# A third expert split into high and low parts, with the low parts subtracted earlier

## The chip, the cores and the metric

One Trainium2 chip, all 8 cores, one program. Each core works on 256 of the 2,048 tokens and holds every weight; nothing is exchanged. The metric is the device time in microseconds of the slowest core; the median of three runs of the kernel before is 61.79 us.

## The reference, cut to what matters

One adaLN block on x[2, 1024, 128]. After an attention over groups of 4 tokens it normalises again and runs 8 experts of width 512 on every token:

```python
h = _layernorm(x) * (1 + cb) + sb
router_probs = softmax(h @ w_router); gate_weights = softmax(h @ w_gating / 0.1)
g = einsum('bsh,ehf->ebsf', h, w_gate); u = einsum('bsh,ehf->ebsf', h, w_up)
expert_out = einsum('ebsf,efh->ebsh', silu(g) * u, w_down)
cw = router_probs * gate_weights; cw = cw / (sum(cw) + 1e-9)
x = x + gb * einsum('ebsh,bse->bsh', expert_out, cw)
```

All inputs and outputs are float32.

## The kernel before

All is written out by hand per engine, with semaphores; each engine takes its instructions in program order. A core computes in transposed form: 128 features on the partitions, 256 tokens along the free axis.

**Order of the work.** SP (lines 266 to 279) loads x, the attention weights, `late`, and then the 8 experts one after the other into `w_raw` (768 KB each). TensorE (PE) starts with dummy multiplications on a zero tile (`warm`, line 442, counts in `WARM`, line 62), computes the attention, and then the second norm: two transposes of x1 (line 622), `WARM["x2"]` = 3 dummies (line 624), the transpose of each normalised tile (line 628) with `WARM["h2"]` = 2 dummies between them. ScalarE (ACT) turns the first tile into `h2` (line 413), VectorE (DVE) the second (line 838).

**The expert phase** (lines 631 to 658) runs over 16 pairs p, two per expert: a pair is 256 of an expert's 512 hidden columns. Per pair there are the gate product g, the up product u, and three pairs later (`LAG` = 3) the down product e. Pair 0 is followed by the router's logits (line 505). Each product has two chunks of 128 columns.

- Experts 0, 1 and 2 (`FIRST_SPLIT` = 3) are multiplied in float32 as they are (`exact`, line 457; a matmul leaves two records).
- From expert 3 on, each weight is split into a rounded high part `w_hi` and a rest `w_lo`, both fp32r, and a product is three fp32r matmuls (`three`, line 461): lo times hi, hi times hi, hi times lo. The moving operand is split alike: `h2_hi` on ACT (line 432), `h2_lo` on DVE (line 859), and per pair `act_hi` on ACT (`high`, line 362) and `act_lo` on DVE (`low`, line 754).
- `SPLITS` (line 88) lists the splits: three weight blocks of 128x512 per expert, two for expert 7: 14 in all. ACT writes `w_hi[i]` (line 359) when the expert has landed, as many by pair as `HI_AT` (line 60) says. POOL writes `w_lo[i]` = `w_raw` - `w_hi[i]` (line 253) in the loop of line 336. Ahead of that loop it waits for `cw_ready` and `h2_lo_ready` (lines 334 and 335).
- `up_split` (line 475) waits before the first split pair for `h2_lo_ready` (line 478), and at each expert's first pair for its low weights. `u_free` lets PE overwrite the up bank when `act_lo` of two pairs earlier is done.

**DVE's queue in the first pairs** (lines 842 to 859): `route_args` (softmax arguments from the logits), `times(0)` (silu(g) times u), three steps of a polynomial for the exponential, `times(1)`, the other four steps, `times(2)`, `route_weights` (9 operations, the last of which sets `cw_ready`), `h2_lo`, `times(3)`. All intermediate values (`e_arg`, `e_int`, `e_frac`, `e_pow`, `e_out`, `cw`, `cw_a`, `cw_b`) lie in SBUF. `then` waits on the operation before it.

**ACT's queue in the first pairs:** h2's first tile, silu(0), splits up to 2, silu(1), splits up to 4, `h2_hi`, silu(2), splits up to 7, silu(3), and so on.

**POOL's further work:** `add` puts an expert's weighted part into the sum (after the splits in `ADD_AT`), and one product for the last expert's weighted input at split `WEIGH_AT`. In pairs 4 to 8 PE also transposes the routing weights and spreads them over the partitions (`PE_AT`, lines 640 to 657).

Of the kernel before, what the change touches and what calls it, by code (L numbers as in the profile page):

```python
# [12 lines left out]

# [2 lines left out]

# [7 lines left out]
I32 = mybir.dt.int32  # L26
ACT = mybir.ActivationFunctionType
AX = mybir.AxisListType
# [13 lines left out]
ORDER = 6  # L42
# [13 lines left out]
RING = 4  # L56
SPREAD = 10

FIRST_SPLIT = 3
HI_AT = {0: 2, 1: 4, 2: 7, 3: 10, 4: 12, 5: 13, 6: 14}  # L60

WARM = {"start": 8, "h": 2, "k": 1, "x1": 1, "x2": 3, "h2": 2}

PE_AT = {"cwT": 4, "cwB": 5}

WEIGH_AT = 11
ADD_AT = {5: 0, 8: 1, 11: 2}

TAKE = LAG + 2

# [1 line left out]
def adaln_block(nc, xs, mod_a, attn_qk, attn_v, late, experts, out_t):  # L72

    P = 128
    D = mod_a.shape[0]
    TILES = 2
    N = TILES * D
    E, F = experts.shape[0], experts.shape[2] // 3
# [8 lines left out]
    GROUPS = 2 * TILES  # L87
# [4 lines left out]
    with ExitStack() as ctx:  # L92
        def sb(name, shape, dt=F32):
            return ctx.enter_context(nc.sbuf_tensor(name, shape, dt))
# [56 lines left out]

        r_peak = sb("r_peak", [P, GROUPS])
        r_total = sb("r_total", [P, GROUPS])
        e_arg = sb("e_arg", [P, GROUPS * E])
        e_int = sb("e_int", [P, GROUPS * E])
        e_frac = sb("e_frac", [P, GROUPS * E])
        e_pow = sb("e_pow", [P, GROUPS * E], I32)
        e_out = sb("e_out", [P, GROUPS * E])
        cw = sb("cw", [P, TILES, E])
        cw_a = sb("cw_a", [P, TILES])  # L160
        cw_b = sb("cw_b", [P, TILES])
        cw_parts = sb("cw_parts", [P, TILES, 2 * E], F32R)
        cwT = sb("cwT", [P, N], F32R)
        cwB = sb("cwB", [P, E, N])
# [23 lines left out]
        proj_ps = e_ps  # L188
        x1T_ps = e_ps[0][:, N:2 * N]
        x2T_ps, logits_ps = (m_ps[0], g_ps[1]), m_ps[1]  # L190


        x_in, mod_a_in, attn_qk_in, attn_v_in, late_in = sem("x_in"), sem("mod_a_in"), sem("attn_qk_in"), sem("attn_v_in"), sem("late_in")
# [30 lines left out]
        def tile(t):  # L224
            return slice(t * P, (t + 1) * P)
# [55 lines left out]
        @block.gpsimd  # L281
        def _(pool):
            def rstd_of(rows, ready):

                pool.wait_ge(var_ready, ready)
                pool.tensor_tensor(rstd[:, rows], var_eps[:, rows], minus_half[:, rows], ALU.pow).then_inc(rstd_ready, 1)  # L286

            links = [0]

            def then(ins):  # L290

                links[0] += 1
                ins.then_inc(pool_link, 1)
                pool.wait_ge(pool_link, links[0])

            def gate(i):

                raw, sign, size = raw_mods[:, i:i + 1], gate_sign[:, i:i + 1], gate_abs[:, i:i + 1]
                then(pool.tensor_scalar(sign, raw, 0.0, 2.0, ALU.is_ge, ALU.mult))
                then(pool.tensor_scalar(sign, sign, -1.0, None, ALU.add))  # L300
                then(pool.tensor_tensor(size, sign, raw, ALU.mult))
                then(pool.tensor_scalar(size, size, MIN_GATE, None, ALU.max))
                return pool.tensor_tensor(gates[:, i:i + 1], size, sign, ALU.mult)

            pool.memset(minus_half[:, :], -0.5)
            then(pool.memset(ident[:, :], 0.0))
            pool.affine_select(out=ident[:, :], in_=ident[:, :], compare_op=ALU.not_equal, fill=1.0, base=0,
                               pattern=[[-1, P]], channel_multiplier=1).then_inc(ident_set, 1)
            pool.memset(zero_one[:, 0:1], 0.0)
            pool.memset(zero_one[:, 1:2], 1.0).then_inc(small_set, 1)  # L310
            then(pool.memset(head_of[:, :], 1.0))
            then(pool.affine_select(out=head_of[:, :], in_=head_of[:, :], compare_op=ALU.is_ge, fill=0.0, base=0,
                                    pattern=[[-HD, HEADS], [0, SPREAD]], channel_multiplier=1))
            pool.affine_select(out=head_of[:, :], in_=head_of[:, :], compare_op=ALU.is_ge, fill=0.0, base=HD - 1,
                               pattern=[[HD, HEADS], [0, SPREAD]], channel_multiplier=-1).then_inc(head_set, 1)
            then(pool.memset(pick[:, :, :], 0.0))
            rstd_of(slice(0, TILES), 1)
            pool.wait_ge(xn_ready, TILES)
            then(pool.affine_select(out=pick[:, :, :], in_=pick[:, :, :], compare_op=ALU.not_equal, fill=1.0, base=0,
                                    pattern=[[-1, E], [0, P]], channel_multiplier=1))  # L320
            pool.affine_select(out=pick_r[:, :, :], in_=pick[:, :, :], compare_op=ALU.not_equal, fill=1.0, base=-E,
                               pattern=[[-1, E], [0, P]], channel_multiplier=1).then_inc(pick_set, 1)

            pool.wait_ge(ga_raw, 1)
            then(gate(GA))
            pool.wait_ge(ident_set, 1)
            pool.tensor_tensor(out_b_rep[:, :], idle[:, :], col(OUT_B).to_broadcast([P, P]), ALU.add)
            pool.tensor_tensor(ga_diag[:, :], ident[:, :], gates[:, 0:1].to_broadcast([P, D]), ALU.mult).then_inc(gate_ready, 1)
            for t in range(TILES):
                rstd_of(slice(t, t + 1), 2 + t)  # L330
            pool.wait_ge(mod_b_raw, 1)
            gate(GB).then_inc(gb_ready, 1)

            pool.wait_ge(cw_ready, 1)
            pool.wait_ge(h2_lo_ready, 1)
            for i in range(len(SPLITS)):
                split_low(pool, i)
                if i + 1 in ADD_AT:
                    add(pool, ADD_AT[i + 1]).then_inc(added, 1)
                if i + 1 == WEIGH_AT:  # L340
                    pool.wait_ge(cwB_ready, E // 2)
                    pool.wait_ge(h2_by_act, 1)
                    pool.wait_ge(h2_by_dve, 1)
                    pool.tensor_tensor(h2w[:, :], h2[:, :], cwB[:, E - 1, :], ALU.mult).then_inc(h2w_ready, 1)
            pool.wait_ge(h2w_hi_ready, 1)
            pool.tensor_tensor(h2w_lo[:, :], h2w[:, :], h2w_hi[:, :].bitcast(F32), ALU.subtract).then_inc(h2w_lo_ready, 1)
            for e in range(len(ADD_AT), E - 2):
                add(pool, e).then_inc(added, 1)

        @block.scalar  # L350
        def _(act):
# [59 lines left out]
            act.wait_ge(cb_ready, 1)  # L411
            act.wait_ge(x2T_up, 1)
            act.activation(h2[:, tile(0)], x2T_ps[0][:, 0:P], ACT.Identity, scale=cb_one[:, :], bias=raw_mods[:, SB:SB + 1]).then_inc(h2_by_act, 1)  # L413
            for p in range(PAIRS):
                if SPLIT_PAIR < p <= IN_PARTS:
                    high(p - 1)
                if p == PE_AT["cwT"]:

                    act.wait_ge(cwT_cleared, 1)
                    act.wait_ge(cwT_up, 1)  # L420
                    act.activation(cwT[0:2 * E, :], m_ps[0][0:2 * E, 0:N], ACT.Copy).then_inc(cwT_ready, 1)
                silu(p)
                i = p - PE_AT["cwB"]
                if 0 <= i < E // 2:
                    act.wait_ge(cwB_up, i + 1)
                    act.activation(cwB[:, 2 * i:2 * i + 2, :], m_ps[(i + 1) % 2][:, :].rearrange("p (e n) -> p e n", e=2),
                                   ACT.Copy).then_inc(cwB_ready, 1)
                split_to(HI_AT.get(p, 0))
                if p == 1:
                    act.wait_ge(h2_by_dve, 1)  # L430
                    act.wait_ge(h2_by_act, 1)
                    act.activation(h2_hi[:, :], h2[:, :], ACT.Copy).then_inc(h2_hi_ready, 1)
                if p == WEIGH_AT:
                    act.wait_ge(h2w_ready, 1)
                    act.activation(h2w_hi[:, :], h2w[:, :], ACT.Copy).then_inc(h2w_hi_ready, 1)
# [225 lines left out]
        def _(dve):  # L661
            links = [0]

            def then(ins):

                links[0] += 1
                ins.then_inc(dve_link, 1)
                dve.wait_ge(dve_link, links[0])
# [54 lines left out]
            def route_exp(steps):  # L723

                for j in steps:
                    if j == 0:
                        then(dve.tensor_scalar(e_out[:, :], e_frac[:, :], SERIES[ORDER], None, ALU.mult))
                    else:
                        by = e_frac[:, :] if j < ORDER else e_pow[:, :].bitcast(F32)
                        then(dve.scalar_tensor_tensor(out=e_out[:, :], in0=e_out[:, :], scalar=SERIES[ORDER - j], in1=by, op0=ALU.add, op1=ALU.mult))  # L730

            def route_weights():

                halves = e_out[:, :].rearrange("p (t r e) -> p t r e", t=TILES, r=2)
                dve.tensor_reduce(r_total[:, :], e_out[:, :].rearrange("p (a e) -> p a e", e=E), AX.X, ALU.add)
                then(dve.tensor_tensor(cw[:, :, :], halves[:, :, 0, :], halves[:, :, 1, :], ALU.mult))
                sums = r_total[:, :].rearrange("p (t r) -> p t r", r=2)
                dve.tensor_tensor(cw_b[:, :], sums[:, :, 0], sums[:, :, 1], ALU.mult)
# [164 lines left out]
```

## Time and profile before

| | |
|---|---|
| median of 3 runs (lowest, highest) | 61.79 us (61.42, 62.05) |
| the profiled execution, its own time | 62.07 us |
| its span on the slowest core, core 1 | 60.4 us |
| PE busy | 56.2 us (93%) |
| DVE / ACT / POOL busy | 33.5 / 31.6 / 32.5 us |
| granted TensorE clock, core 1 | 1.000 |

The span runs from the core's first to its last instruction; the execution's own time has 1.7 us more around it. The traces are read on core 1 unless a row names another.

### The profile page before, as it was taken

To read this page: it belongs to the slowest core of one execution; us is meant where nothing else is said; L and a number is where in the kernel's file an instruction comes from. 1 tells how busy PE (TensorE), PEld (TensorE's weight loads), DVE (VectorE), ACT (ScalarE), POOL (GpSimd) and SP (SyncE) were. 2 spreads that over 40 slices of the span, in tenths; PEclk is the share of its full clock that TensorE was granted. 3 is DMA by queue.
4 is the path that set the end of the run, shared out by engine and by line. 5 is a ranking of instruction groups with operands and counts; after the bars stand their busy time and mean duration, and the time that the engine had idled before them with its cause. 6 is when DMAs were issued, how large, how long until landed. Compare 5 with 4: busy or idle time off the path is not lost.

```text
span 60.4 us, 1143 instructions; the slowest of 8 cores (59.5 to 60.4 us)
## 1 busy us (share of the span) xinstructions
PE 56.2 (93%) x390; PEld 53.0 (88%) x390; DVE 33.5 (56%) x95; ACT 31.6 (52%) x63; POOL 32.5 (54%) x52
## 2 busy tenths in 40 slices
PE   2999999989998999999999999999999999999930
PEld 2997999979797988888889999999999999999910
DVE  2054319292864089987034529646868759754720
ACT  4401533193233389998299797674646744621000
POOL 4964914700193000005999999999999990431000
PEclk9999999999999999999999999999999999999999
DMA  0761768999999999997200000000000000000011
GB/s 0 187 84 35 220 122 200 297 350 309 289 366 324 326 326 301 350 343 277 94 0 0 11 5 0 0 0 0 0 5 0 0 0 0 11 0 0 0 43 43
DMA packets 2166, 7.43 MB, mean 123 GB/s; under 512 B 240, under 2 KB 1008, under 8 KB 2160
## 3 DMA queue, kind: packets, MB, share of 16 engines
q1 hardware_dynamic: 2016, 7.29, 39.4%
q10 hardware_dynamic: 144, 0.07, 0.4%
q8 instruction: 3, 0.05, 0.3%
q14 instruction: 3, 0.02, 0.2%
HBM read 7.22 MB, written 0.13 MB: 122 GB/s over the span
## 4 chain that ended last, share of the span: by engine, by line
PE 88%; DVE 4%; issue 1%; ACT 1%; ACTq 0%; DVEq 0%
PE g L459 9%; PE m L444 9%; PE u L459 9%; PE e L459 9%; PE g L466 4%; PE u L466 4%; PE u L465 4%; PE g L465 4%; PE u L464 4%; PE g L464 4%; PE e L466 3%; PE e L465 3%; PE e L464 3%; PE m L453 3%; PE g L608 3%; PE m L587 3%
## 5 line engine op out<-in xcount | busy, mean ns | idle before, releaser
L253 POOL TENSOR_TENSOR w_lo<-w_raw,w_hi 128x512 fp32r<-128x512 f32 x14 | 17.6, 1285 | 9.0 <-DVE h_lo L859 9.0
L372 ACT ACTIVATE silu_g<-g 128x512 f32<-128x512 f32 x16 | 9.5, 592 | 4.8 <-PE g L466 2.5
L359 ACT ACTIVATE w_hi<-w_raw 128x512 fp32r<-128x512 f32 x14 | 8.3, 621 | 0.7 <-DMA w_raw<-experts 0.5
L752 DVE TENSOR_TENSOR act_f<-silu_g,u 128x512 f32<-128x512 f32 x8 | 5.5, 686 | 4.7 <-issue 2.8
L757 DVE TENSOR_TENSOR act_lo<-u,act_hi 128x512 fp32r<-128x512 f32 x8 | 5.5, 692 | 4.3 <-ACT act_hi L366 4.3
L444 PE MATMUL m<-idle 128*128 128x128 f32 x30 | 6.0, 358 | 1.1 <-DVE idle L777 1.1
L366 ACT ACTIVATE act_hi<-u 128x512 fp32r<-128x512 f32 x8 | 4.8, 598 | 3.9 <-DVE u L752 3.9
L459 PE MATMUL g<-h,w_raw 128*128 128x256 f32 (+1 forms) x28 | 6.5, 355 | 0.2 <-ACT h L413 0.2
L752 DVE TENSOR_TENSOR u<-silu_g,u 128x512 f32<-128x512 f32 x8 | 5.6, 696 | 1.8 <-PE u L466 1.5
L459 PE MATMUL u<-h,w_raw 128*128 128x256 f32 (+1 forms) x28 | 6.4, 349 | 0.0
L444 PEld LDWEIGHTS m<-idle 128*128 128x128 f32 x30 | 5.4, 265 | 1.1 <-DVE idle L777 1.1
L464 PE MATMUL g<-h_hi,w_lo 128*128 128x256 f32 x20 | 6.3, 317 | 0.0
L262 POOL TENSOR_TENSOR acc<-acc,part 128x256 f32<-128x256 f32 x6 | 4.4, 739 | 3.5 <-DVE part L766 3.4
L459 PE MATMUL e<-act_f,w_raw 128*128 128x256 f32 x24 | 6.2, 378 | 0.0
L466 PE MATMUL g<-h_lo,w_hi 128*128 128x256 f32 x20 | 5.6, 280 | 0.0
L465 PE MATMUL g<-h_hi,w_hi 128*128 128x256 f32 x20 | 5.6, 279 | 0.0
L459 PEld LDWEIGHTS g<-h,w_raw 128*128 128x128 f32 x28 | 4.7, 190 | 0.8 <-issue 0.4
L459 PEld LDWEIGHTS u<-h,w_raw 128*128 128x128 f32 x28 | 4.9, 191 | 0.5
L459 PEld LDWEIGHTS e<-act_f,w_raw 128*128 128x128 f32 x24 | 4.3, 190 | 0.4
L286 POOL TENSOR_TENSOR rstd<-var_eps,minus_half 128x1 f32<-128x1 f32 (+1 forms) x3 | 1.8, 616 | 5.1 <-DVE var_eps L681 5.0
L466 PE MATMUL e<-act_lo,w_hi 128*128 128x256 f32 x16 | 4.5, 280 | 0.0
L466 PE MATMUL u<-h_lo,w_hi 128*128 128x256 f32 x16 | 4.5, 279 | 0.0
(163 smaller groups left out, 128.3 us busy)
## 6 DMA issues: line engine op xcount, KB each, us to landing
w_raw<-experts SPq DMA_DIRECT2D x8, 768.0 KB, 14.6
late_sb<-late SPq DMA_DIRECT2D x1, 264.0 KB, 2.8
attn_qk_sb<-attn_qk SPq DMA_DIRECT2D x1, 192.0 KB, 2.5
attn_v_sb<-attn_v SPq DMA_DIRECT2D x1, 192.0 KB, 2.5
x<-xs SPq DMA_DIRECT2D x1, 132.0 KB, 2.1
mod_a_sb<-mod_a SPq DMA_DIRECT2D x1, 128.0 KB, 3.6
out_t<-acc SPq DMA_DIRECT2D x1, 64.0 KB, 1.6
out_t<-acc ACTq DMA_DIRECT2D x1, 64.0 KB, 1.7
```

The costliest lines, as they stand in the source:

```text
L253: eng.tensor_tensor(w_lo[:, e - FIRST_SPLIT, m, :], w_raw[:, e, m, :], w_hi[:, e - FIRST_SPLIT, m, :].bitcast(F32), ALU.subtract).then_inc ...
L262: return eng.tensor_tensor(acc[:, :], acc[:, :], part[:, e % 2, :], ALU.add)
L359: act.activation(w_hi[:, e - FIRST_SPLIT, m, :], w_raw[:, e, m, :], ACT.Copy).then_inc(w_hi_done, 1)
L366: act.activation(act_hi[:, p % RING, :], u_ps[p % 2][:, :], ACT.Copy).then_inc(hi_done, 1)
L372: act.activation(silu_g[:, p % 2, :], g_ps[p % 2][:, :], ACT.Silu).then_inc(silu_done, 1)
L444: pe.matmul(bank[:, 0:P], idle[:, :], idle[:, :], start=True, stop=True)
L459: return pe.matmul(out, w_raw[:, e, m, tile(chunk)], moving, start=first, stop=end)
L464: pe.matmul(out, w_lo[:, e - FIRST_SPLIT, m, tile(chunk)], hi, start=first, stop=False)
L465: pe.matmul(out, w_hi[:, e - FIRST_SPLIT, m, tile(chunk)], hi, start=False, stop=False)
L466: return pe.matmul(out, w_hi[:, e - FIRST_SPLIT, m, tile(chunk)], lo, start=False, stop=end)
L752: dve.tensor_tensor(out, silu_g[:, p % 2, :], u_ps[p % 2][:, :], ALU.mult).then_inc(act_done, 1)
L757: dve.tensor_tensor(act_lo[:, p % RING, :], u_ps[p % 2][:, :], act_hi[:, p % RING, :].bitcast(F32), ALU.subtract).then_inc(lo_done, 1)
```

## The change

Expert 2 is split as well (`FIRST_SPLIT` = 2): 17 splits instead of 14, pairs 4 and 5 go through `up_split` and `down_split`. POOL no longer waits for `cw_ready` and `h2_lo_ready`; its subtractions start behind its gate computation as soon as `w_hi` is there. ACT writes two `w_hi` blocks ahead of silu(0) (`HI_FIRST`). `e_arg`, `e_pow`, `e_out`, `cw` and `cw_b` move to PSUM, into the bank of the logits; `e_int`, `e_frac`, `cw_a` and `r_total` stay in SBUF, and the last two results of the polynomial go to SBUF as `e_mid` and `e_exp`. The dummies of the second norm go from 3 to 1 and from 2 to 1. The places of POOL's adds and of the last expert's product move.

```diff
-FIRST_SPLIT = 3
-HI_AT = {0: 2, 1: 4, 2: 7, 3: 10, 4: 12, 5: 13, 6: 14}
-
-WARM = {"start": 8, "h": 2, "k": 1, "x1": 1, "x2": 3, "h2": 2}
+FIRST_SPLIT = 2
+HI_FIRST = 2
+HI_AT = {0: 3, 1: 5, 2: 7, 3: 9, 4: 10, 5: 11, 6: 12, 7: 13, 8: 14, 9: 15, 10: 16, 11: 17}
+
+WARM = {"start": 8, "h": 2, "k": 1, "x1": 1, "x2": 1, "h2": 1}
...
-ADD_AT = {5: 0, 8: 1, 11: 2}
+SUB_WEIGH = 15
+ADD_AT = {12: 0, 14: 1, 17: 2}
...
-        e_arg = sb("e_arg", [P, GROUPS * E])
         e_int = sb("e_int", [P, GROUPS * E])
         e_frac = sb("e_frac", [P, GROUPS * E])
-        e_pow = sb("e_pow", [P, GROUPS * E], I32)
-        e_out = sb("e_out", [P, GROUPS * E])
-        cw = sb("cw", [P, TILES, E])
+        e_mid = sb("e_mid", [P, GROUPS * E])
+        e_exp = sb("e_exp", [P, GROUPS * E])
         cw_a = sb("cw_a", [P, TILES])
-        cw_b = sb("cw_b", [P, TILES])
...
+        widths = {"logits": GROUPS * E, "e_arg": GROUPS * E, "e_pow": GROUPS * E, "e_out": GROUPS * E, "cw": TILES * E, "cw_b": TILES}
+        ends = dict(zip(widths, itertools.accumulate(widths.values())))
+
+        def route(name):
+
+            return m_ps[1][:, ends[name] - widths[name]:ends[name]]
+
+        e_arg, e_pow, e_out, cw_b = route("e_arg"), route("e_pow").bitcast(I32), route("e_out"), route("cw_b")
+        cw = route("cw").rearrange("p (t e) -> p t e", t=TILES)
...
-            pool.wait_ge(cw_ready, 1)
-            pool.wait_ge(h2_lo_ready, 1)
             for i in range(len(SPLITS)):
                 split_low(pool, i)
                 if i + 1 in ADD_AT:
                     add(pool, ADD_AT[i + 1]).then_inc(added, 1)
-                if i + 1 == WEIGH_AT:
+                if i + 1 == SUB_WEIGH:
...
             act.activation(h2[:, tile(0)], x2T_ps[0][:, 0:P], ACT.Identity, scale=cb_one[:, :], bias=raw_mods[:, SB:SB + 1]).then_inc(h2_by_act, 1)
+            split_to(HI_FIRST)
...
                         by = e_frac[:, :] if j < ORDER else e_pow[:, :].bitcast(F32)
-                        then(dve.scalar_tensor_tensor(out=e_out[:, :], in0=e_out[:, :], scalar=SERIES[ORDER - j], in1=by, op0=ALU.add, op1=ALU.mult))
+                        source = e_out if j < ORDER else e_mid
+                        target = e_out if j < ORDER - 1 else (e_mid, e_exp)[j - (ORDER - 1)]
+                        then(dve.scalar_tensor_tensor(out=target[:, :], in0=source[:, :], scalar=SERIES[ORDER - j], in1=by, op0=ALU.add, op1=ALU.mult))
...
-                halves = e_out[:, :].rearrange("p (t r e) -> p t r e", t=TILES, r=2)
-                dve.tensor_reduce(r_total[:, :], e_out[:, :].rearrange("p (a e) -> p a e", e=E), AX.X, ALU.add)
+                halves = e_exp[:, :].rearrange("p (t r e) -> p t r e", t=TILES, r=2)
+                dve.tensor_reduce(r_total[:, :], e_exp[:, :].rearrange("p (a e) -> p a e", e=E), AX.X, ALU.add)
```

## Rows read from the trace of the kernel before

**Rows 1.** Spans and granted clocks: the two longest of the eight cores.

```profile
core 1: 60.4 us, clock 1.000
...
core 5: 60.3 us, clock 1.000
```

**Rows 2.** The page's first part, busy time by engine.

```profile
PE 56.2 (93%) x390; PEld 53.0 (88%) x390; DVE 33.5 (56%) x95; ACT 31.6 (52%) x63; POOL 32.5 (54%) x52
```

**Rows 3.** Chain that ended last: start us, us, engine, tile, line, records.

```profile
17.32 0.67 PE m L444 x6
...
18.22 0.47 ACT h L413
...
18.82 0.68 PE g L459 x4
...
26.47 0.86 PE e L459 x4
27.34 0.86 PE g L459 x4
...
35.48 0.12 PE g L464
...
36.19 0.12 PE u L464
```

**Rows 4.** DVE timeline, second norm: start us, us, instruction, idle before it.

```profile
17.07 0.35 DVE L833 TENSOR_SCALAR xn<-x,moments,rstd 128x128 f32<-128x128 f32 x1 [0.15 <-POOL rstd L286]
17.66 0.35 DVE L833 TENSOR_SCALAR xn<-x,moments,rstd 128x128 f32<-128x128 f32 x1 [0.24 <-POOL rstd L286]
```

**Rows 5.** DVE timeline, the routing beside pairs 0 to 3.

```profile
21.23 0.19 DVE L714 TENSOR_REDUCE r_peak<-m 128x4 f32<-128x32 f32 x1 [1.70 <-PE m L505]
...
25.28 0.69 DVE L752 TENSOR_TENSOR act_f<-silu_g,u 128x512 f32<-128x512 f32 x1
...
25.98 0.17 DVE L736 TENSOR_TENSOR cw<-e_out 128x16 f32<-128x16 f32 x1
26.18 0.16 DVE L738 TENSOR_TENSOR cw_b<-r_total 128x2 f32<-128x2 f32 x1
...
27.36 0.42 DVE L859 TENSOR_TENSOR h_lo<-h,h_hi 128x256 fp32r<-128x256 f32 x1
```

**Rows 6.** Groups by line and shape: VectorE operations from and into SBUF and PSUM.

```profile
L833 DVE TENSOR_SCALAR xn<-x,moments,rstd 128x128 f32<-128x128 f32 x2 | 0.7, 346 | 0.4 <-POOL rstd L286 0.4
L838 DVE TENSOR_SCALAR h<-g,cb_one,raw_mods 128x128 f32<-128x128 f32 x1 | 0.4, 409 | 0.8 <-PE g L628 0.8
L720 DVE TENSOR_TENSOR e_frac<-e_arg,e_int 128x32 f32<-128x32 f32 x1 | 0.2, 193 | 0.0
L715 DVE TENSOR_TENSOR e_arg<-m,r_peak 128x32 f32<-128x32 f32 x1 | 0.2, 191 | 0.0
L752 DVE TENSOR_TENSOR act_f<-silu_g,u 128x512 f32<-128x512 f32 x8 | 5.5, 686 | 4.7 <-issue 2.8 <-PE u L466 0.9 <-ACT silu_g L372 0.8
L752 DVE TENSOR_TENSOR u<-silu_g,u 128x512 f32<-128x512 f32 x8 | 5.6, 696 | 1.8 <-PE u L466 1.5
```

**Rows 7.** POOL timeline: the end of the gate and the first subtractions.

```profile
18.74 0.19 POOL L303 TENSOR_TENSOR gates<-gate_abs,gate_sign 128x1 f32<-128x1 f32 x1
27.91 6.23 POOL L253 TENSOR_TENSOR w_lo<-w_raw,w_hi 128x512 fp32r<-128x512 f32 x5 [8.98 <-DVE h_lo L859]
34.09 0.74 POOL L262 TENSOR_TENSOR acc<-acc,part 128x256 f32<-128x256 f32 x1
34.78 3.77 POOL L253 TENSOR_TENSOR w_lo<-w_raw,w_hi 128x512 fp32r<-128x512 f32 x3
```

**Rows 8.** ACT timeline: weight splits that waited for an expert's load.

```profile
21.28 1.15 ACT L359 ACTIVATE w_hi<-w_raw 128x512 fp32r<-128x512 f32 x2 [0.25 <-DMA w_raw<-experts]
...
28.48 0.63 ACT L359 ACTIVATE w_hi<-w_raw 128x512 fp32r<-128x512 f32 x1 [0.24 <-DMA w_raw<-experts]
```

**Rows 9.** The same on core 6.

```profile
22.68 1.15 ACT L359 ACTIVATE w_hi<-w_raw 128x512 fp32r<-128x512 f32 x2 [2.25 <-DMA w_raw<-experts]
```

More of the change, by code:

```diff
@@ L16 @@
+import itertools
 import math
```

## The prediction

> **What bounds the kernel now.** I read the spans first: all eight cores lie within a microsecond, core 1 is the slowest, so I work on it [rows 1]. The page's first part has PE busy 93% of the span while no other engine reaches 60% [rows 2]. The chain of waits says whether that is the bound: from 18.82 us to the last product there is no wait in it, PE follows PE [rows 3]. So a PE record less before or in the expert phase shortens the span by its own length, as long as no operand comes late. Which operand is next to be late is read from DVE's and POOL's timelines [rows 5, 7]: DVE works without a pause from 21.23 us to the end of `h2_lo` at 27.36 + 0.42 = 27.78, and POOL stands idle 8.98 us until that moment, then subtracts back to back.
>
> **Dummies: -0.45 us.** Three dummies of x2 are six records in 0.67 us, directly ahead of the first tile's transpose [rows 3]. Two go, 4/6 x 0.67 = 0.45. What is late next? The transpose needs the normalised tile, ready at 17.07 + 0.35 = 17.42 [rows 4]; PE would be there at 17.99 - 0.45 = 17.54. So all 0.45 counts. The second tile is ready at 18.01 [rows 4]; its transpose (0.12) and h2's second half (0.41, rows 6) end about 18.75, and PE wants that half at about 19.5, behind the 1.13 us of the first half's products from 18.37. The dummy between the transposes lies beside ACT's 0.47 us, so its removal is worth nothing. Without the cover, the second tile would have to be 0.7 us later to cost anything.
>
> **Expert 2 in three fp32r products: -0.94 us.** An exact block (g, u or e of one pair, two chunks) takes 0.86 us: pair 4's g begins at 27.34, 0.87 behind the block at 26.47. A split block takes 36.19 - 35.48 = 0.71 [rows 3]. Expert 2 has 2 pairs of 3 blocks: 6 x (0.865 - 0.709) = 0.94. ACT gets three more `w_hi` (0.57 each, two in 1.15, rows 8) and two more `act_hi`, DVE two more `act_lo`, POOL three more subtractions. These engines are busy 52 to 56% [rows 2]; POOL gains the 8.98 us of idle time [rows 7], more than 3 x 1.25. The last expert's product now follows 15 subtractions from 19.6, so about 38.5; before it followed 11 from 27.91, which is 41.6 without the adds between them [rows 7], so it comes earlier too. I cost all that at nothing. If the chain u, silu product, high part, low part lost its slack in pairs 4 and 5, it would cost some tenths.
>
> **The new early need: `h2_lo` before pair 4.** Before, its first reader was pair 6; now pair 4 waits for it with everything behind it in PE's queue. PE arrives at 27.34 - 0.45 = 26.89. DVE's queue is not shortened. It begins at the logits, which also come 0.45 earlier, and is contiguous, so `h2_lo` ends at 27.78 - 0.45 = 27.33 at best. Handing a result to PE takes 0.13 (h2 ends at 18.22 + 0.47 = 18.69, PE starts at 18.82, rows 3). Floor of the stall: 27.33 + 0.13 - 26.89 = 0.57.
>
> **Values in PSUM: +0.2 us.** 21 operations ahead of `h2_lo` get a PSUM operand or result they did not have (6 in `route_args`, 7 in the polynomial, 8 in `route_weights`). The nearest rows: the same small operation from PSUM takes 191 and from SBUF 193 ns; a 512-wide one into PSUM 696 against 686 [rows 6]. The far rows: a 128-wide operation takes 409 ns from PSUM and 346 from SBUF [rows 6]. So -2 to 63 ns each, nothing to 1.3 us in all; I take 10 ns, 21 x 0.010 = 0.2, by the rows nearest in size. The Trainium skill (VectorE: DVE Perf Modes, the section on the TRN2 errata) gives the fixed part of a VectorE operation as 58 cycles from SBUF and 120 from PSUM; as an estimate by that page, 62 cycles at 0.96 GHz for 21 operations is 1.4 us. The 128-wide pair agrees with it, the 32-wide pair does not.
>
> **DVE beside a running POOL: 0 to 3 us, I take 1.6.** Three operations of DVE's queue still have two tensor inputs in SBUF: cw = e_exp x e_exp, cw_b = r_total x r_total, and `h2_lo` = h2 - h2_hi. In the trace of before they stand at 25.98, 26.18 and 27.36, all while POOL is idle [rows 5, 7], so no row shows both engines streaming at once. Now POOL runs there. Expert loads land (28.48 - 21.28) / 3 = 2.4 us apart [rows 8]: expert 2 at 18.9, two `w_hi` to 20.0, the first subtraction at about 19.6, then one per 6.23 / 5 = 1.246 us, with `w_hi` always ahead. A 256-wide POOL operation has a step of 34.78 - 34.09 = 0.69 [rows 7], so 256 more elements cost 0.556, and 1.1 of each 1.246 us is streaming. If the two engines exclude each other for a whole operation, then: the product of e_exp comes at a random phase and waits 0 to 1.25, mean 0.6; POOL takes the next subtraction at once, and the product of r_total, 0.2 later [rows 5], waits 1.05; `h2_lo` follows that one by 27.36 - 26.18 = 1.18 and meets the end of the same subtraction, wait 0.1 or so. Sum 0.6 + 1.05 + 0.1 = 1.75, from 1.1 to 2.5. If they don't exclude each other, it is 0. No row of this trace decides. I take the upper case, since a subtraction streams nearly all the time, a little below its mean (1.6) as some phases meet the gap between two subtractions. The Trainium skill (SBUF — State Buffer, § Who interferes with whom) says that a VectorE instruction with two SBUF inputs contends with a GpSimd instruction that reads SBUF, and that the loser blocks for the whole instruction. By that page the price is the one above; nothing here shows it yet.
>
> **Sum.** -0.45 - 0.94 + 0.57 + 0.2 + 1.6 = +1.0 us, on the profiled execution 62.07 to 63.1. That execution is 0.28 above the median of the runs shown, 61.79; on the median it is 62.8. Over eight cores the slowest takes a later phase than the mean of one, which stands against the spans' small slack; I leave it out of the point and in the range.
>
> **Rivals.**
> (A) No exclusion, the other side. POOL and DVE stream side by side and only the floor of the stall is left: -0.45 - 0.94 + 0.57 + 0.2 = -0.62, 61.2 us; with PSUM for nothing 61.0. It turns to slower from 0.6 us of waits on DVE. For it: the second tile's xn, with its SBUF input, takes the same 346 ns beside POOL's small gate operations [rows 4, 6, 7]. Against it: those have one element each, nothing like 512.
> (B) One wait alone. DVE gets in between two subtractions, or only the product of e_exp meets one: 0.6 instead of 1.6, the sum is 0.0, 61.8.
> (C) PSUM at the far price without exclusion: 21 x 0.063 = 1.3 in place of 0.2 gives +0.5, 62.3. For it: the 128-wide rows. Against: the 32-wide ones, which are the shapes moved.
> (D) ACT's two splits ahead of silu(0) wait for expert 2. On core 1 they are done by 20.0, when silu(0) is due, and cost nothing. On core 6 expert 3 lands at 22.68 [rows 9], expert 2 so at 20.3, silu(0) is near 21.5 and DVE's chain 0.5 later. Without exclusion that is -0.62 + 0.5 = -0.1, less the 0.3 us that such a core is ahead: 61.4. Its part in the forecast is inside the range.
> A last thing at the upper end: PE would stand for 2 us at pair 4, which it never did in the expert phase. If its clock went from 2.4 to 1.2 GHz behind that, some blocks of 0.71 us would take double, 1 us or more.
>
> **How the numbers follow.** Forecast (exclusion in full) 0.46, range 62.2 to 63.8; A and D together 0.32, 60.9 to 61.5; B 0.14; C 0.08. A measurement of this kernel tells about 1% (0.62 us, below 61.17 or above 62.41) from no change. Faster by over 1%: two thirds of A and D, some of B, and what I may have missed in slack elsewhere, 0.30. Within 1%: the rest of A and D, most of B, half of C, and the forecast's low edge, 0.26. Slower: 0.44. The range over all is 60.9 to 63.8; the forecast's own is 62.2 to 63.8.
>
> **What the changed profile would show.** PE's first product of the experts at about 18.4; blocks of 0.71 us in pairs 4 and 5; PE waiting for DVE `h2_lo` ahead of pair 4, 0.8 us if A holds and 1.9 to 3.3 in the forecast; the products of e_exp and r_total about 1 us apart instead of 0.2, each ending with a POOL subtraction; steps of 0.21 to 0.23 between the small operations of the polynomial (0.27 if C holds). The prediction is wrong if DVE's 6.1 us from first routing operation to `h2_lo` stay as they are.

## The result: slower, 65.61 us

The changed kernel takes 65.61 us (median of 5 runs, 64.85 to 65.67) against 61.79 us, a ratio of 1.058 with an interval of 1.052 to 1.063: 3.8 us more. Forecast were 62.8 us and a range up to 63.8. The sign and the place were right, the size was not. The profiled execution took 64.85 us. On two of the three chips of the experiments the granted clock sat at 0.81 for a stretch in the kernel before as well (on chip 3 in all seven of its runs, on chip 0 in four of seven, at 66.21 to 66.44 us where the other three took 62.00 to 62.26), so times there are set only against the kernel before on the same chip, and readings are taken from cores at one clock.

Spans and granted clocks of the changed kernel come first again:

```profile
core 1: 63.1 us, clock 0.970
core 2: 62.9 us, clock 0.973
core 3: 60.8 us, clock 1.000
...
core 6: 60.6 us, clock 1.000
```

Two cores kept the full clock and are about 2 us shorter than the rest; before, no core was below 0.996. The page of core 1 says when it fell (busy tenths and granted clock in 40 slices of 1.58 us):

```profile
PE 56.6 (90%) x396; PEld 53.0 (84%) x396; DVE 36.3 (58%) x97; ACT 33.6 (53%) x68; POOL 36.5 (58%) x55
...
PE   2998999999999999608999999999999999999940
...
PEclk9999999999999999995589999999999999999998
...
L472 PE MATMUL g<-h_hi,w_lo 128*128 128x256 f32 x24 | 7.7, 319 | 2.4 <-DVE h_lo L869 2.4
```

PE has one hole, 2.4 us long, it waits there for `h2_lo`, and in the two slices behind the hole the clock is at 0.5. DVE's timeline on core 1 has the reason of the hole:

```profile
24.93 0.18 DVE L745 TENSOR_REDUCE r_total<-e_exp 128x4 f32<-128x32 f32 x1
25.02 0.92 DVE L746 TENSOR_TENSOR m<-e_exp 128x16 f32<-128x16 f32 x1
25.98 1.17 DVE L748 TENSOR_TENSOR m<-r_total 128x2 f32<-128x2 f32 x1
...
28.19 0.44 DVE L869 TENSOR_TENSOR h_lo<-h,h_hi 128x256 fp32r<-128x256 f32 x1
```

The two products with both inputs in SBUF (the same ones as in [rows 5], 0.17 and 0.16 there) are the only long small ones: 0.92 and 1.17. The second, of 2 elements per partition, takes 1.13 to 1.19 on all eight cores; the first takes 0.17 to 0.92, by its phase. `h2_lo` came at the end of a subtraction and shows next to no wait, 0.44 against 0.42. POOL's timeline on core 1 shows what ran beside them, a subtraction behind a subtraction where [rows 7] have 8.98 us of rest:

```profile
19.69 11.31 POOL L262 TENSOR_TENSOR w_lo<-w_raw,w_hi 128x512 fp32r<-128x512 f32 x9 [1.49 <-ACT w_hi L366]
...
25.85 1.28 POOL L262 TENSOR_TENSOR w_lo<-w_raw,w_hi 128x512 fp32r<-128x512 f32 x1
...
28.29 1.48 POOL L262 TENSOR_TENSOR w_lo<-w_raw,w_hi 128x512 fp32r<-128x512 f32 x1
```

The first line holds nine subtractions, the other two are single ones out of it. The product of r_total runs from 25.98 to 27.15, the subtraction beside it from 25.85 to 27.13: the product ends with it, as the prediction had it. The blocking goes both ways: the subtraction that starts at 28.29, while `h2_lo` runs (28.19 to 28.63), takes 1.48 instead of 1.28, and on all eight cores the one in that place takes 1.46 to 1.49.

Then PE, core 1 above and core 3 (full clock) below, each from its own timeline (start, length, operation, wait):

```profile
28.68 0.58 PE L472 MATMUL g<-h_hi,w_lo 128*128 128x256 f32 x1 [2.37 <-DVE h_lo L869]
29.06 0.41 PE L473 MATMUL g<-h_hi,w_hi 128*128 128x256 f32 x1
29.27 0.41 PE L474 MATMUL g<-h_lo,w_hi 128*128 128x256 f32 x1
...
31.41 1.36 PE L467 MATMUL e<-act_f,w_raw 128*128 128x256 f32 x4
...
32.74 0.37 PE L472 MATMUL g<-h_hi,w_lo 128*128 128x256 f32 x1
```

```profile
27.86 0.38 PE L472 MATMUL g<-h_hi,w_lo 128*128 128x256 f32 x1 [1.58 <-DVE h_lo L869]
28.09 0.28 PE L473 MATMUL g<-h_hi,w_hi 128*128 128x256 f32 x1
28.20 0.28 PE L474 MATMUL g<-h_lo,w_hi 128*128 128x256 f32 x1
...
29.40 1.03 PE L467 MATMUL e<-act_f,w_raw 128*128 128x256 f32 x4
...
30.40 0.36 PE L472 MATMUL g<-h_hi,w_lo 128*128 128x256 f32 x1
```

Where one product follows the other (the second and third line), they start 0.21 us apart on core 1 and 0.11 to 0.12 on core 3. Pair 4 lasts 32.74 - 28.68 = 4.06 us there and 30.40 - 27.86 = 2.54 here: 1.52 us for the clock. The windows of core 1 name its level (us from:to, length, busy us of PE, PEld, DVE, ACT, POOL, granted clock, DMA share, GB/s):

```profile
27.00:28.00 1.00, 0.00 (x0) 0.00 (x0) 0.86 (x6) 0.00 (x0) 1.00 (x2) 1.00 0.94 356
28.00:29.00 1.00, 0.32 (x1) 0.32 (x2) 0.97 (x4) 0.00 (x0) 1.00 (x2) 0.83 0.92 387
29.00:30.00 1.00, 1.00 (x6) 1.00 (x6) 0.23 (x1) 0.00 (x0) 1.00 (x2) 0.50 0.18 74
30.00:31.00 1.00, 1.00 (x7) 1.00 (x7) 0.00 (x0) 0.00 (x0) 1.00 (x1) 0.50 0.00 0
31.00:32.00 1.00, 1.00 (x5) 0.91 (x5) 0.00 (x0) 0.00 (x0) 0.00 (x1) 0.50 0.00 0
32.00:33.00 1.00, 1.00 (x8) 0.80 (x7) 0.00 (x0) 0.00 (x0) 0.00 (x0) 0.96 0.00 0
```

The hole lasts from 26.31 (28.68 less the wait) to 28.68. In the window in which PE starts again the mean is 0.83, then come three at 0.50, which is 1.2 GHz, and near 32 us it is back at 2.4.

**The account.** The expert phase is read from the first expert product to the end of the last `acc` on DVE, and pairs by the start of their gate products.

| us | core 3 (full clock) | core 1 |
|---|---|---|
| expert phase before, after | 39.44, 41.02 | 39.39, 43.30 |
| expert 2 split, as forecast | -0.94 | -0.94 |
| pair 3 to pair 4: 4.33 and 5.12 where it was 2.66 and 2.59 | +1.67 | +2.53 |
| pair 4 to pair 5, by the clock | 0 | +1.52 |
| step of the split products, 12 pairs x 0.04 | +0.48 | +0.48 |
| pair 6's wait | +0.26 | +0.26 |
| sum, measured | +1.47, +1.58 | +3.85, +3.91 |

About 0.1 us stays unassigned on either. The rows of the step and of pair 6's wait are shown by experiments below. Ahead of the phase, from the attention's projection to the first expert product, it is 3.71 us before and 3.42 after, 0.29 less. 3.91 - 0.29 = 3.6 of the 3.8 us. (The profiled execution itself shows less, 64.85 against 62.07, as its stages before the projection were 0.73 us shorter: 14.38 against 15.11 on core 1.)

### The profile page after: what moved, and what is told of

The parts are those of the page before. It is cut to its first block, busy times and chain, and to the rows that moved or that the text cites. A ratio compares the mean times of both kernels' runs of the same rounds, so it can differ in the third digit from the quotient of the medians.

```text
span 63.1 us, 1167 instructions; the slowest of 8 cores (60.6 to 63.1 us)
## 1 busy us (share of the span) xinstructions
PE 56.6 (90%) x396; PEld 53.0 (84%) x396; DVE 36.3 (58%) x97; ACT 33.6 (53%) x68; POOL 36.5 (58%) x55
## 4 chain that ended last, share of the span: by engine, by line
PE 72%; DVE 14%; DMA 6%; issue 2%; SPq 1%; ACT 1%; ACTq 0%; DVEq 0%
DMA mod_a_sb<-mod_a 6%; PE g L472 5%; PE u L472 5%; PE u L474 5%; PE g L474 5%; PE u L473 5%; PE g L473 5%; PE e L467 5%; PE e L474 4%; PE e L472 4%; PE e L473 4%; DVE act_f L762 3%; PE m L461 3%; PE g L616 3%; PE m L595 2%
## 5 line engine op out<-in xcount | busy, mean ns | idle before, releaser
L262 POOL TENSOR_TENSOR w_lo<-w_raw,w_hi 128x512 fp32r<-128x512 f32 x17 | 21.7, 1298 | 8.8 <-ACT w_hi L366 8.8
L366 ACT ACTIVATE w_hi<-w_raw 128x512 fp32r<-128x512 f32 x17 | 10.4, 628 | 1.4 <-DMA w_raw<-experts 1.3
L767 DVE TENSOR_TENSOR act_lo<-u,act_hi 128x512 fp32r<-128x512 f32 x10 | 6.9, 692 | 5.5 <-ACT act_hi L373 5.5
L472 PEld LDWEIGHTS g<-h_hi,w_lo 128*128 128x128 f32 x24 | 4.8, 198 | 2.8 <-DVE h_lo L869 2.8
L472 PE MATMUL u<-h_hi,w_lo 128*128 128x256 f32 x20 | 6.0, 300 | 0.0
L473 PE MATMUL u<-h_hi,w_hi 128*128 128x256 f32 x20 | 5.9, 294 | 0.0
L472 PE MATMUL e<-act_hi,w_lo 128*128 128x256 f32 x20 | 5.7, 282 | 0.0
L473 PE MATMUL e<-act_hi,w_hi 128*128 128x256 f32 x20 | 5.6, 280 | 0.0
L473 PEld LDWEIGHTS g<-h_hi,w_hi 128*128 128x128 f32 x24 | 4.8, 202 | 0.1
L474 PEld LDWEIGHTS g<-h_lo,w_hi 128*128 128x128 f32 x24 | 4.8, 199 | 0.0
```

The costliest lines, as they stand in the source:

```text
L262: eng.tensor_tensor(w_lo[:, e - FIRST_SPLIT, m, :], w_raw[:, e, m, :], w_hi[:, e - FIRST_SPLIT, m, :].bitcast(F32), ALU.subtract).then_inc ...
L366: act.activation(w_hi[:, e - FIRST_SPLIT, m, :], w_raw[:, e, m, :], ACT.Copy).then_inc(w_hi_done, 1)
L472: pe.matmul(out, w_lo[:, e - FIRST_SPLIT, m, tile(chunk)], hi, start=first, stop=False)
L473: pe.matmul(out, w_hi[:, e - FIRST_SPLIT, m, tile(chunk)], hi, start=False, stop=False)
L474: return pe.matmul(out, w_hi[:, e - FIRST_SPLIT, m, tile(chunk)], lo, start=False, stop=end)
L767: dve.tensor_tensor(act_lo[:, p % RING, :], u_ps[p % 2][:, :], act_hi[:, p % RING, :].bitcast(F32), ALU.subtract).then_inc(lo_done, 1)
```

## The experiments

All are the changed kernel with the edit shown, unless it says that they start from the kernel before. The theory: exclusion of DVE and POOL makes the hole, and the hole makes the half clock. The rivals: the hole alone costs all of it, or the products are slow for their new PSUM results, or something in the new layout slows every product.

**POOL pauses (chip 3).**

```diff
+POOL_PAUSE = 3
...
             for i in range(len(SPLITS)):
+                if i == POOL_PAUSE:
+                    pool.wait_ge(cw_ready, 1)
+                    pool.wait_ge(h2_lo_ready, 1)
                 split_low(pool, i)
```

> The changed kernel, but POOL stops after its third subtraction until cw_ready and h2_lo_ready, so that no subtraction runs beside DVE's three operations with two SBUF inputs. Theory (the two engines exclude each other, and the wait of PE that follows lets its clock fall): the products of e_exp and r_total take 0.17 us again, h2_lo ends about 6.7 us after the first routing operation instead of 8.4, PE waits 0.5 to 0.9 us ahead of pair 4, the granted clock stays at 1.00 on all cores, and the time falls from 65.6 to 61.7 to 62.6 us. Rival (DVE is late for another reason: PSUM operands, or h2_hi): the wait ahead of pair 4 stays at 1.6 to 2.4 us and the time near 65.6.

Measured 63.51 us (63.09 to 63.78) against 64.38 (64.01 to 66.47) of the kernel before: 0.987. The expected 61.7 to 62.6 us can't be set against it, as this chip's 0.81 stretches are in both. DVE's timeline on core 6:

```profile
24.93 0.17 DVE L750 TENSOR_TENSOR m<-e_exp 128x16 f32<-128x16 f32 x1
25.14 0.17 DVE L752 TENSOR_TENSOR m<-r_total 128x2 f32<-128x2 f32 x1
```

The same instructions with the same PSUM results, and POOL at rest: 0.17 each. `h2_lo` ends 6.64 us after the first routing operation, the wait ahead of pair 4 is 0.34 to 0.53 us, pair 3 to 4 takes 3.35, and no core is at 0.50 behind it. On this chip the change without the overlap is faster than the kernel before. At full clock it is not, as the run with padding below shows.

**Fill the hole (chip 3, and again on chip 12).**

```diff
-WARM = {"start": 8, "h": 2, "k": 1, "x1": 1, "x2": 1, "h2": 1}
+WARM = {"start": 8, "h": 2, "k": 1, "x1": 1, "x2": 1, "h2": 1, "stall": 7}
...
                 if p == FIRST_SPLIT * PAIRS_E:
+                    pe.wait_ge(silu_done, p - 1)
+                    warm(WARM["stall"], g_ps[p % 2])
                     pe.wait_ge(h2_lo_ready, 1)
```

> The changed kernel with seven dummies (14 records, about 1.6 us) on PE inside its wait ahead of pair 4; POOL and DVE as they are. Theory (of the 3.8 us lost, some 2 come from the fallen clock, 1.2 from the wait itself): clock 1.00 on all cores, h2_lo as late as before, time 62.7 to 63.7 us. Rival (the fallen clock is only a sign and the wait carries the loss): the time stays above 64.8.

65.38 against 64.38, 1.016. No core is at 0.50 behind the hole. As a ratio this lies where the theory had it (62.7 to 63.7 us on 61.79 are 1.015 to 1.031), as a time it is above the rival's 64.8; with the 0.81 stretches it settles neither. The same on a chip without them, with the changed kernel beside it:

> The changed kernel with seven dummies in PE's wait ahead of pair 4, once more, on the chip of the next run. Theory (the half clock comes from PE standing there): no core's granted clock reaches 0.50 behind the wait, the time is 1 to 2 us below that of the changed kernel on this chip. Rival (clock and wait are separate, the half clock comes by the chip's own doing): cores at 0.50 here as well, the same time.

> The changed kernel, as the measure for the run with dummies. Theory: 0.50 behind the wait on most cores, each with an expert phase 1.5 to 2.2 us longer than that of a core of the same die without it; ratio to the kernel before 1.04 to 1.06.

On chip 12 the kernel before took 61.93, the changed one 65.67 (1.053, 1.045 to 1.061), the filled one 64.36 (1.038, 1.034 to 1.042). PE's timeline of core 4, the slowest of the filled kernel, and DVE's beside it:

```profile
26.77 1.72 PE L452 MATMUL g<-idle 128*128 128x128 f32 x14
29.66 0.39 PE L472 MATMUL g<-h_hi,w_lo 128*128 128x256 f32 x1 [1.16 <-DVE h_lo L871]
```

```profile
25.65 1.27 DVE L748 TENSOR_TENSOR m<-e_exp 128x16 f32<-128x16 f32 x1
26.95 1.17 DVE L750 TENSOR_TENSOR m<-r_total 128x2 f32<-128x2 f32 x1
```

The products wait as long as ever, pair 4 still comes late, and yet the clock is 0.997 or more on every core. In the changed kernel beside it seven cores are at 0.973, and only core 6, with a wait of 1.88 us, is at 1.000. What the fallen clock costs over eight cores is 65.67 - 64.36 = 1.3 us by the medians and (1.053 - 1.038) x 61.93 = 0.9 by the ratios, which leave out two of the four runs of the changed kernel, one of them of 68.05 us. The other 2.4 us are still there: the expert phases of the filled kernel are 41.08 to 42.14. Core 4, whose first product waited a full 1.1 us, is the longest, and sets the time.

**The changed kernel again, chip 0.**

> The changed kernel itself, beside the kernel before on the chip of this call, as the measure for the three that follow. Theory: ratio to the kernel before between 1.03 and 1.06, h2_lo 8 to 8.5 us after the first routing operation, PE waiting 1.6 to 2.4 us ahead of pair 4; cores whose wait is longest get the half clock behind it. Rival (the first result was a matter of that chip): ratio near 1.00.

69.36 against 66.21 to 66.44, the four runs of the kernel before that had the 0.81 as well: 1.047. The second product took 1.17 to 1.18 on every core. The guess that the longest waits get the half clock fell: core 6 waited 2.89 us and stayed at 0.81, core 1 waited 1.87 and went to 0.50, core 7 waited 1.55 and stayed. Length of the wait is not all that decides. Core 6 also shows a kin of rival D: its splits of expert 2 waited 1.87 us for the load and cost DVE nothing, but those of expert 3, ahead of pair 2's silu, waited 0.68, and DVE stood 0.61 us for that silu.

**One operand of each product in PSUM, POOL unpaused (chip 0).** The gate half of the exponentials and its sums go to PSUM, so each product has one SBUF input; this costs one polynomial step and one reduce.

```diff
+        e_gate, r_gate = route("e_gate").rearrange("p (t e) -> p t e", t=TILES), route("r_gate")
...
-                then(dve.tensor_tensor(cw[:, :, :], halves[:, :, 0, :], halves[:, :, 1, :], ALU.mult))
+                then(dve.tensor_tensor(cw[:, :, :], e_exp[:, :, :], e_gate[:, :, :], ALU.mult))
-                dve.tensor_tensor(cw_b[:, :], sums[:, :, 0], sums[:, :, 1], ALU.mult)
+                dve.tensor_tensor(cw_b[:, :], r_total[:, :], r_gate[:, :], ALU.mult)
```

> The changed kernel, POOL unpaused, with one operand of each of the two products (gate half of the exponentials, their sums) written to PSUM, so that only h2_lo has two SBUF tensor inputs; one more small polynomial step and one more reduction. Theory (two SBUF inputs are what meets POOL): both products take 0.17 us in every core, h2_lo alone waits, 0 to 1.25 us; it ends 6.5 to 7.7 us after the first routing operation instead of 8.4, the wait ahead of pair 4 is 0.7 to 2 us, ratio to the kernel before 0.99 to 1.02. Rival (any DVE operation on SBUF meets POOL, whatever its inputs): the products stay near 1 us and the ratio is that of the changed kernel.

67.4 against 66.21, 1.018. On all eight cores the two products are back at 0.17 with POOL running, and now `h2_lo`, which kept two SBUF inputs, meets POOL at another phase: 0.44 on one core, 0.65 to 1.12 on seven. Core 6:

```profile
25.02 0.17 DVE L754 TENSOR_TENSOR m<-e_exp,m 128x16 f32<-128x16 f32 x1
25.22 0.17 DVE L755 TENSOR_TENSOR m<-r_total,m 128x2 f32<-128x2 f32 x1
...
26.42 1.12 DVE L876 TENSOR_TENSOR h_lo<-h,h_hi 128x256 fp32r<-128x256 f32 x1
```

So it is the second SBUF input, neither the PSUM result nor mere company of POOL, that waits. That is the rule of the Trainium skill (SBUF — State Buffer, § Who interferes with whom) which the prediction named: whoever comes second is blocked for the whole instruction. The runs agree: 1.17 us for a product of 2 elements beside subtractions of 1.25 to 1.3, and 0.2 us more for the subtraction that comes second to `h2_lo`.

**The kernel before with fewer dummies (chip 3).** Edit: `WARM["x2"]` 3 to 1, `WARM["h2"]` 2 to 1.

> The kernel before with the change's dummies alone (3 to 1, 2 to 1 in the second norm). Theory: the expert phase starts 0.45 us earlier behind the projection and all of it is kept, 61.35 us, clock 1.00. Rival (the second tile or h2_lo is late, or the clock falls with fewer dummies): no gain or a loss, 61.8 or more.

64.12 against 64.38, not told apart; the stage from the projection to the first expert product shrinks by 3.71 - 3.42 = 0.29 on every core, not 0.45, with nothing else changed. The timelines of core 1 tell why, the weight load and the matmul of the first tile's transpose in the kernel before and then the load in the changed one:

```profile
17.72 0.14 PEld L628 LDWEIGHTS m<-ident,xn 128*128 128x128 f32 x1
17.83 0.27 PE L628 MATMUL m<-ident,xn 128*128 128x128 f32 x1
```

```profile
16.75 0.14 PEld L636 LDWEIGHTS m<-ident,xn 128*128 128x128 f32 x1
```

The tile is what the transpose loads as its weights. The prediction took 17.99 for the start of the transpose. That is where the record of the last dummy ends [rows 3]; the matmul itself starts at 17.83 and its load at 17.72, 0.27 us earlier than assumed, with the tile ready at 17.42. Now the tile is ready at 16.35 + 0.34 = 16.69 and the load follows at 16.75. So the load could move up by 17.72 - 17.42 - 0.06 = 0.24 us only, measured from the projection 2.61 to 2.37; the other 0.05 comes as the matmul now starts with its load.

**The kernel before, buffers moved by 32 bytes (chip 3).** The new values in PSUM had moved `h2_hi` and all that lies behind it in SBUF. One edit does that alone:

```diff
         cw_b = sb("cw_b", [P, TILES])
+        pad = sb("pad", [P, 8])
         cw_parts = sb("cw_parts", [P, TILES, 2 * E], F32R)
```

> The kernel before with one unused SBUF buffer of 32 bytes per partition ahead of cw_parts, which moves h2_hi, h2_lo, act_hi and act_lo from an address that is a multiple of 64 bytes to one that is 32 off, as they lie in the changed kernel. Theory (the address makes the longer step of the fp32r products in the changed kernel): a pair of split products takes 2.16 us instead of 2.12, and the time rises by 0.3 to 0.4 us. Rival (POOL, DVE or ACT beside them make it): 2.12 and 61.8.

64.47 against 64.38: the time cannot settle it, the trace does. Chain of the kernel before (core 1), the first gate product of three pairs in a row, then of this one (core 0), the second:

```profile
42.61 0.12 PE g L464
...
44.73 0.12 PE g L464
...
46.85 0.12 PE g L464
```

```profile
43.41 0.12 PE g L466
...
45.57 0.12 PE g L466
...
47.73 0.12 PE g L466
```

2.12 us a pair becomes 2.16, on all eight cores. The changed kernel has 2.16 too; its twelve split pairs make 0.48 us.

**Pause and 32 bytes of padding (chip 0).** As the first experiment, with the `pad` above.

> The changed kernel with POOL's pause after three subtractions and one unused 32-byte buffer that brings h2_hi, h2_lo, act_hi and act_lo back to multiples of 64 bytes. Theory (address sets the step of the split products): against the run with the pause alone the late pairs take 2.12 us instead of 2.16, 30 split blocks win 0.4 us together, ratio to the kernel before 0.975 to 0.985. Rival (engines beside make the step longer): 2.16 stays, ratio 0.985 to 0.99.

65.69 against 66.21, 0.992, a little above what either side had. On the four cores at full clock a pair takes 2.136 us, neither 2.16 nor the expected 2.12, and the expert phase 39.76 to 39.79. Half of the theory fell: another place gives another step, but back to a multiple of 64 is not enough. These cores also price the change without the overlap at full clock: the phase is 0.4 us longer than the 39.36 of the kernel before and the stage ahead of it 0.29 shorter, so nothing is won. The one run with no core at 0.81 says the same, 62.19 us against 62.00 to 62.26.

**`h2_lo` first (chip 0).** Pause and padding, and on DVE:

```diff
                 if p == 2:
-                    route_weights()
-                if p == 2:
                     dve.wait_ge(h2_hi_ready, 1)
                     dve.tensor_tensor(h2_lo[:, :], h2[:, :], h2_hi[:, :].bitcast(F32), ALU.subtract).then_inc(h2_lo_ready, 1)
+                if p == 2:
+                    route_weights()
```

> The run before, with h2_lo moved ahead of route_weights in DVE's queue. Theory (all that is left of PE's wait ahead of pair 4 is DVE's order): h2_lo ends some 1.5 us earlier, no wait ahead of pair 4, ratio to the kernel before 0.96 to 0.975, and faster than both kernels. Rival (the next operand, cw or w_lo of expert 3, is as late): the wait moves to the routing transpose or to pair 6 and the ratio stays at 0.98.

64.88 against 66.21, 0.98, which is the rival's ratio. The wait ahead of pair 4 is gone, as the theory had it, and the expert phase on the four cores at full clock is 38.92, 0.85 us shorter than in the run before; but a wait is left where the rival put it, in pair 6, whose up product needs `act_lo` of pair 4. ACT's timeline of core 4 has the cause, a copy that waits for PE's transpose of the routing weights, ahead of pair 4's silu:

```profile
28.74 0.37 ACT L434 ACTIVATE cwT<-m 16x256 fp32r<-16x256 f32 x1 [2.66 <-PE m L669]
29.02 0.57 ACT L384 ACTIVATE silu_g<-g 128x512 f32<-128x512 f32 x1
```

**silu ahead of the copy, and another place (chip 12).** As the last, with `silu(p)` moved ahead of the `cwT` copy; the second kernel also has the `pad` at 24 columns instead of 8, 96 bytes.

> The best kernel so far (POOL's pause, aligned buffers, h2_lo first), with silu(4) ahead of the copy of the transposed routing weights in ACT's queue. Theory (silu(4) waited 2.7 us behind that copy, and so act_hi and act_lo of pair 4 came 0.3 us late for pair 6's up product): the wait in pair 6 goes, the expert phase on a core at full clock takes 38.6 to 38.7 us instead of 38.92, ratio to the kernel before about 0.975 and nothing else moves. Rival (pair 6 waits for something else, such as the order of the copies behind it): 38.9 stays.

> The run with silu(4) first, and the unused buffer 96 instead of 32 bytes long, so that h2_hi, h2_lo, act_hi and act_lo lie 64 bytes off a multiple of 128, as in the kernel before. Theory (what is left between 2.12 and 2.14 us a pair is in those addresses too): the late pairs take 2.12 us, the expert phase 0.1 to 0.2 us less. Rival (only the multiple of 64 counts, the rest is from the other buffers' places or from engines beside): 2.14 stays.

60.92 us (0.983, 0.979 to 0.986) and 60.62 us (0.979, 0.974 to 0.984), against 61.93. In the first, pair 6's interval fell from 2.78 to 2.52 and the expert phase is 38.65 to 38.69; in the second, the pairs are back at 2.12, and the rival that only the multiple of 64 counts is out. Its expert phase is 38.33 to 38.37 on all cores, 1.0 below the 39.36 of most cores of the kernel before: the full 0.94 of expert 2. Core 0, PE, DVE and POOL:

```profile
26.51 0.47 PE L477 MATMUL g<-h_hi,w_lo 128*128 128x256 f32 x1
```

```profile
25.48 0.42 DVE L872 TENSOR_TENSOR h_lo<-h,h_hi 128x256 fp32r<-128x256 f32 x1
...
25.91 0.17 DVE L751 TENSOR_TENSOR m<-e_exp 128x16 f32<-128x16 f32 x1
26.12 0.17 DVE L753 TENSOR_TENSOR m<-r_total 128x2 f32<-128x2 f32 x1
```

```profile
19.59 3.73 POOL L264 TENSOR_TENSOR w_lo<-w_raw,w_hi 128x512 fp32r<-128x512 f32 x3 [0.83 <-ACT w_hi L371]
27.49 5.03 POOL L264 TENSOR_TENSOR w_lo<-w_raw,w_hi 128x512 fp32r<-128x512 f32 x4 [4.17 <-DVE cw_parts L759]
```

No wait is left ahead of pair 4. POOL takes expert 2's three blocks early, where they are needed, rests 4.17 us while DVE's products run, and is in time with the others. This version is 2.1% faster than the kernel before, beyond its interval, and 5 us faster than the changed one.

## Why the prediction missed, step by step

The forecast was +1.0 us and the kernel lost 3.8. The step that failed first is the **last thing at the upper end**: the half clock behind the stall was named, priced at 1 us or more and left out of the sum; with it the forecast would have been 63.8 us or more, the edge of its range and beyond. The forecast's own stall, 0.57 + 1.6 us of waiting, was 2.2 us; the cores show 1.58 to 2.37, and six of eight went to 1.2 GHz. It cost 1.52 us on core 1 and 0.9 to 1.3 us between the filled and the changed kernel. It belonged in the sum of the very case that was forecast.

That is not all. The filled kernel, without the fallen clock, has a ratio of 1.038, which on 61.79 is 64.1 us (63.9 to 64.4 by its interval) and still above the range's 63.8. So the terms put at nothing or left in the range failed as well. By its terms:

- **Exclusion, +1.6: right.** On core 1 the product of r_total waited 1.01 us against 1.05 expected, `h2_lo` 0.02 against 0.1, and the product of e_exp 0.75; over all cores and runs that last wait was nothing to 1.1, against a mean of 0.6. What was mis-sized is the step to eight cores: the time is the slowest core's, near the upper end of that phase, not at its mean. That was left "in the range", and is worth about 0.4 to 0.5 (1.1 on core 4 of the filled kernel).
- **Floor of the stall, +0.57: right.** With POOL at rest pair 3 to 4 takes 3.35 against 2.59, 0.76 more, and the forecast without exclusion had 0.57 + 0.2.
- **Expert 2, -0.94: right in itself** (1.0 in the last version), but each of the 36 split blocks was 0.013 longer than before through the buffers' new places, +0.48. No term stood for that.
- **"ACT and the chain at nothing":** off by 0.26, the copy of `cwT` ahead of pair 4's silu. The prediction gave this chain "some tenths" if its slack went, and did not look at what stands ahead of it in ACT's queue.
- **Dummies, -0.45:** -0.29. The tile, ready at 17.42, was compared with 17.54, the end of the last dummy's record less 0.45, which was taken for the start of the transposing matmul, and found in time. It is due at the weight load, 17.72 - 0.45 = 17.27, and there it is late.
- **PSUM, +0.2:** about 0.1. From r_peak to the reduce it is 4.72 us against 4.65, and from the reduce to `h2_lo`, with POOL at rest, 1.51 against 1.48. The 32-wide rows decided rightly between the ends; the estimate of 1.4 us by the Trainium skill (VectorE: DVE Perf Modes, the errata of TRN2) is not borne out by this chain of small operations.

Without the clock it is +2.4 us on chip 12 instead of +1.0: 0.48 + 0.26 + 0.16 + some 0.45 for the slowest core, less 0.1 for PSUM, is 1.25 of the 1.4 missing.

Of the rivals, A is out: the engines exclude each other. Its own 61.2 us would have missed too, since the kernel without the overlap, at full clock, is level with the kernel before. B held on two of the eight cores, 3 and 6, where only the product of r_total waited; the other six set the time. C is out, PSUM cost 0.1. D did not show in the changed kernel's profile, where DVE waited for no silu. It came one expert later on two cores of other runs, through the splits of expert 3 ahead of pair 2's silu: DVE stood 0.61 us on core 6 on chip 0, and 0.22 on core 3 of the filled kernel on chip 12.

## What to carry to other kernels

Where a forecast contains a hole in PE of about 2 us, the clock behind it belongs in the sum, and a price that depends on phase is taken at the slowest core's end, not at the mean. In these runs work on POOL cost DVE nothing where its small products had one SBUF input (0.17 us) and up to 1.1 us each where they had two: give POOL the stretch that it needs early and stop it ahead of DVE's two-input operations on the critical path. Before an engine's earlier result is relied on, read what waits ahead of it in the same queue, and after any change of buffers compare the step of untouched products.

## What had not been expected of the hardware

- The step of an fp32r product hangs on where its buffers lie. A late pair takes 2.12 us with `h2_hi` at byte 170944 or 183104 of the partition (64 above a multiple of 128), 2.136 at 183040 (a multiple of 128) and 2.16 at 170976 or 183008 (32 off a multiple of 64). All buffers behind it move with it, so which of them counts is open.
- The half clock does not follow the length of the wait alone: in one execution waits of 1.92 to 2.58 us were followed by 0.50 on seven cores, and one of 1.88 on the eighth was not; in another, 2.89 did not fall and 1.87 did. Seven dummies at the start of the hole kept it up even with 1.16 us of wait behind them. What else decides stays open.
- Beside running subtractions on POOL, a VectorE product of 2 elements per partition can cost 1.17 us, and one of 16 elements 1.27.
